# Pair sums of the attention weights on GpSimd: one addition of 2048 columns per step instead of two of 1024

### Which function is being tuned?

```python
def _L0_xattn_ref(q, k, v, Wq, bq, Wk, bk, Wv, bv, Wo, bo, use_causal_mask):
    qh = _split_heads(q @ Wq + bq, B)
    kh = _split_heads(k @ Wk + bk, B)
    vh = _split_heads(v @ Wv + bv, B)
    logits = jnp.einsum('bhqd,bhkd->bhqk', qh, kh) / jnp.sqrt(PROJ_DIM)
    tril = jnp.tril(jnp.ones((S, S)))
    logits = logits + jnp.log(tril * 1e-09 + 1e-09)
    attn = jax.nn.softmax(logits, axis=-1)
    out = jnp.einsum('bhqk,bhkd->bhqd', attn, vh)
    ...
    return out @ Wo + bo

x = x + _L0_xattn_ref(_layernorm(x), ctx_1024, ctx_1024, ...)
x = x + _L0_ffn_ref(_layernorm(x), ...)   # quantized weights and activations, exact gelu
```

### Which lines change?

One `tensor_tensor` of GpSimd covers all four heads of a step. It waits for the exponentials of all four, where the first of the two operations waited for two of them, and it raises the semaphore of the pair sums by 4 once, where each of the two raised it by 2. In the odd blocks the low half of the keys (`low_part(..., 0)`) is now made after all of step 2, where it was made between the two additions of step 2; the low half of the queries (`low_part(..., 1)`) comes after the additions of step 3, as before.

```diff
@@ -709,14 +709,12 @@
                     blk = i * NB + t
                     for p in range(4):
                         pair = blk * 4 + p
-                        for j in (0, 2):
-                            if j == 0:
-                                pool.wait_ge(s_sum, pair + 1)
-                            pool.wait_ge(s_exp, blk * 16 + (p * 4 + j + 4))
-                            pool.tensor_tensor(pair_sum[:, p % 2, j:j + 2, :], probT[:, p % 2, j:j + 2, 0, :], probT[:, p % 2, j:j + 2, 1, :],
-                                               ALU.add).then_inc(s_pre, 2)
-                            if t % 2 == 1 and (p, j) in ((2, 0), (3, 2)):
-                                low_part(i * 2 + (2 + t // 2), 0 if p == 2 else 1)
+                        pool.wait_ge(s_sum, pair + 1)
+                        pool.wait_ge(s_exp, blk * 16 + (p * 4 + 6))
+                        pool.tensor_tensor(pair_sum[:, p % 2, :, :], probT[:, p % 2, :, 0, :], probT[:, p % 2, :, 1, :],
+                                           ALU.add).then_inc(s_pre, 4)
+                        if t % 2 == 1 and p >= 2:
+                            low_part(i * 2 + (2 + t // 2), p - 2)
                         if p == 0:
                             normalise(blk, t, i)
```

### Where does the old version spend its time?

One profiled execution on the slowest core, in us unless ns is written; L12 is line 12 of the kernel. 1 busy time (PEld: TensorE's weight loads), 2 busy tenths in 40 slices (PEclk: granted clock), 3 DMA queues, 4 the chain that ended last, 5 costly groups with the idle time before them and its releaser, 6 DMA issues. The chain is left out here.

```text
span 3839.8 us, 63125 instructions
## 1 busy us (share of the span) xinstructions
PE 3534.3 (92%) x19257; PEld 1360.0 (35%) x19257; DVE 2548.0 (66%) x3962; ACT 2154.4 (56%) x2499; POOL 1664.1 (43%) x817
## 2 busy tenths in 40 slices
PE   5979996999999999999999999996897999979999
PEld 3434442223222222322323232332443444434444
DVE  6766765767767667677676676764774444467776
ACT  4552222466656666666666666664664555556664
POOL 0000001577767777777767777776662111100000
PEclk9989998899999999999999999998998999989999
DMA  5754454123131322313222231323884544466562
GB/s 197 236 192 166 164 180 136 41 77 84 56 82 55 81 72 70 81 56 81 60 74 73 68 81 56 81 69 116 300 281 172 197 185 193 186 272 239 214 245 109
DMA packets 221127, 516.33 MB, mean 134 GB/s; under 512 B 38284, under 2 KB 72332, under 8 KB 194192
## 3 DMA queue, kind: packets, MB, share of 16 engines
q1 hardware_dynamic: 188724, 414.03, 33.5%
q10 hardware_dynamic: 32256, 100.67, 6.8%
HBM read 276.58 MB, written 186.14 MB: 121 GB/s over the span
## 5 line engine op out<-in xcount | busy, mean ns | idle before, releaser
L752 DVE TENSOR_REDUCE p_half_max<-p_scores 128x1 f32<-128x512 f32 x2096 | 1335.4, 685 | 531.5 <-PE p_scores L868 490.2
L716 POOL TENSOR_TENSOR p_pair_sum<-p_probT 128x1024 f32<-128x1024 f32 x512 | 1203.8, 2351 | 557.0 <-ACT p_probT L840 557.0
L840 ACT ACTIVATE p_probT<-p_scoresT 128x1024 f32<-128x1024 f32 x1024 | 1014.1, 1024 | 577.5 <-PE p_scoresT L888 289.0
L868 PE MATMUL p_scores<-p_kq 96*128 96x512 f16 x2096 | 738.8, 391 | 111.4 <-DVE p_half_max L752 40.9
L888 PE MATMUL p_scoresT<-p_kq 106*128 106x512 f16 x2048 | 645.5, 381 | 0.0
L898 PE MATMUL p_acc<-p_probT,p_v 128*32 128x512 f32 x4112 | 516.3, 609 | 0.0
L868 PEld LDWEIGHTS p_scores<-p_kq 96*128 96x128 f16 x2096 | 163.8, 97 | 881.1 <-DVE p_half_max L752 592.9
L1316 PE MATMUL p_acc<-p_hi,all_win 128*128 128x512 f16 x1024 | 389.9, 381 | 12.2 <-POOL p_lo L1221 12.2
L1316 PE MATMUL p_acc<-p_lo,all_win 128*128 128x512 f16 x1024 | 389.7, 381 | 0.0
L1267 DVE TENSOR_REDUCE p_high<-p_g 128x1 f32<-128x2048 f32 x64 | 146.3, 2286 | 246.8 <-ACT p_g L1298 246.8
L1298 ACT ACTIVATE p_g<-p_acc,p_b_in,p_alpha 128x512 f32<-128x512 f32 x256 | 193.7, 777 | 174.3 <-PE p_acc L1316 174.2
(11 more groups left out here) (183 smaller groups left out, 3960.8 us busy)
## 6 DMA issues: line engine op xcount, KB each, us to landing
h_s<-p_g SPq DMA_DIRECT2D x64, 1024.0 KB, 3.9
p_h<-h_s SPq DMA_DIRECT2D x64, 1024.0 KB, 8.1
p_kq<-p_hi_lo SPq DMA_DIRECT2D x396, 128.0 KB, 2.4
p_x<-x SPq DMA_DIRECT2D x35, 1024.0 KB, 8.4
p_ctx<-ctxT SPq DMA_DIRECT2D x33, 1024.0 KB, 5.4
p_oT<-oT_s SPq DMA_DIRECT2D x36, 512.0 KB, 4.7
p_raw<-kT_s SPq DMA_DIRECT2D x34, 512.0 KB, 4.5
p_raw<-qT_s SPq DMA_DIRECT2D x34, 512.0 KB, 5.5
```

The source lines that it names most:

```text
L716: pool.tensor_tensor(pair_sum[:, p % 2, j:j + 2, :], probT[:, p % 2, j:j + 2, 0, :], probT[:, p % 2, j:j + 2, 1, :], ALU.add).then_inc(s_p ...
L752: dve.tensor_reduce(half_max[:, par, j * 4 + n // 2, n % 2:n % 2 + 1], scores[:, u % 2, :], axis=AX.X, op=ALU.max, negate=True).then_inc(s ...
L840: act.activation(probT[:, p % 2, j, :, :], scoresT[:, j % 2, :, :], ACT.Exp).then_inc(s_exp, 1)
L868: pe.matmul(scores[:, u % 2, :], kq[par][0:QK, 1, j, (t % 2 * 4 + qt) * P:(t % 2 * 4 + qt + 1) * P], kq[par][0:QK, 0, j, half * CH:(half + ...
```

### How fast was the old version?

| | before |
|---|---|
| time, median of 3 runs | 3824.17 us |
| time of the profiled execution | 3841.79 us |
| span in the profile | 3839.8 us |
| mean granted clock of TensorE | 0.97 |
| PE busy | 3534.3 us (92%) |
| DVE busy | 2548.0 us (66%) |
| ACT busy | 2154.4 us (56%) |
| POOL busy | 1664.1 us (43%) |
| 1500 to 2100 us of the span: PE, DVE, ACT, POOL busy | 572.16, 419.46, 383.17, 434.27 us |

### What was predicted before the run?

TensorE is busy about 95% of attention, so GpSimd matters only where something waits for it; 35 us at middle reloads plus 6 us at turn's ends, 41 us less a few for fewer instructions, gave 3862 us, range 3832 to 3885 us.

### Did it help?

New time over old: 1.0179, so slower.

| | before | after |
|---|---|---|
| median of the timed runs | 3825.9 us (4 runs) | 3897.41 us (4 runs) |
| lowest and highest | 3823.2, 3831.82 | 3893.24, 3898.42 |
| ratio, 95% interval | | 1.0179, 1.0162 to 1.0197 |
| span of the profiled execution | 3839.8 us | 3894.9 us |
| mean granted clock of TensorE | 0.97 | 0.963 |

The ratio makes the cost about 68 us (0.0179 times 3826); the two medians are 71.5 us apart. The two profiled executions are only 55 us apart, because that of before took 3841.79 us, some 16 us above its median, and that of after 3896.88 us, at its median.

A forecast was written before the change was run, and what follows sets the result against it.

The forecast's parts named there:

- where the delay comes from: Step 3 of odd blocks: late low half moves the kq transfers and the softmax sums queued behind them back by about 2.2 us.
- the step sums: Work after a step's last exponential grows from 2.35 to 4.6 us; sums consumed about 6 us after it, few new stalls.
- fewer operations: Merging removes 256 operations; GpSimd saves perhaps 0.1 us a step, on no path, with the merged addition estimated at 4.6 us.
- the middle reload: Reload of kq in the middle of each turn passes on all of the 2.2 us: 16 times 2.2 is 35 us.
- the reload at the turn's end: Sums came some 1.8 us before the reciprocal, so about 0.4 us is exposed: 16 times 0.4 is 6 us.
- which additions matter: Exposed path placed in step 3 of the odd blocks, where the low half follows the last addition; delay about 2.2 us.
- the sum: Whole kernel: 35 us at middle reloads and 6 us at turn's ends, 41 us slower, less a few us for fewer instructions.

### Why the prediction had the right cause and too small a sum

The main cause of the slowdown is that the reload of the key and query halves starts 2.18 us later, 31 times. GpSimd makes the low half of the queries after the last addition of an odd block; the merged addition ends 4.53 instead of 2.35 us after the last exponential; SyncE's queue starts its reload when the low half is there, and the softmax sums stand behind the reload in that queue. Shown by: all steps merged but the low half made ahead of the addition, 3821.23 us against 3840.05 before; merged in that one step of eight alone, 3906.86 us against 3840.05; two additions in the steps 2 and 3 of the odd blocks and merged everywhere else, 3836.39 against 3834.29. In the kernel after, a middle half turn (from the reload in a turn's middle to that at its end) takes 2.18 us more, and the other half turn 1.6 us more where the clock doesn't fall.

**Right: where the delay comes from.** The prediction named the late low half, the queue behind it and VectorE's wait for the sums, and gave 2.2 us for the delay. It measured 2.18 us at every reload.

**Right: the step sums are no cost.** It said that sums are consumed about 6 us after the last exponential and that few stalls would come of it. In the kernel after, the median is 6.4 us, and TensorE's weight loads waited for a pair sum once in the attention stage; with 192 of 256 steps merged the kernel took the time of before.

**Right in size: nothing is gained by fewer operations.** It took 4.6 us for the merged addition by estimate; it took 4.53, so a step saves 0.17 us of GpSimd, on no path.

**Right in size, and one wait missed: the middle reload.** It gave 16 times 2.2 us, passed on through VectorE's wait for the sums. From the middle reload to the one at the turn's end the median went from 59.62 to 61.80 us, 2.18 us more. But most of this is paid elsewhere. TensorE has come to wait for the halves themselves, 1.7 us behind each of the 16 middle reloads and 27.2 us in all, where it waited behind none of them before; VectorE's waits for the sums behind these reloads grew only from 24.0 to 27.2 us. A turn had 1.5 us of waiting behind its middle reload and has 3.4 now. The forecast of the size didn't depend on which engine waits, as the reciprocal comes 17.6 us behind the reload in both kernels.

**Wrong: the reload at the turn's end, put at 0.4 us each and 6 us in all.** It was sized from one turn, in which the reciprocal came 19.38 us after the reload without a wait, while the queue needs about 17.6. This looked like 1.8 us of slack. But in that turn TensorE had a granted clock of 0.54 from 1552.8 to 1556.5, at the turn's start: 16 matmuls took 3.59 us where the same group takes 1.92. In the six of the 15 half turns that took 60.2 to 60.4 us, with no fall of the clock, the reciprocal came 17.6 to 18.3 us after the reload, so there was little slack, or a short wait already. The shortest of the 15 half turns behind this reload took 60.18 us before and 61.79 after, 1.6 us more, and 15 times 1.6 is 24 us. VectorE's waits for the sums behind these reloads grew from 2.7 to 16.0 us. With 16 times 2.18 for the middle reloads the sum is 59 us, an estimate from these two traces, where the prediction had 41.

**Open: what the clock adds.** The prediction had no term for it. PE has 19257 matmuls in both kernels and was busy 17.2 us longer. Of the stretches of 5 us between 700 and 2640 us, 14 had a granted clock under 0.9 before and 23 after, and the shortfall of clock in them adds up to 16.9 and 29.6 us. This is not a cost of 13 us, as many of the falls in the kernel after stand ahead of a wait and only shorten it; the last section has one. In the profiled pair the lengthened half turns point the other way. 15 times 2.18 and 15 times 1.6 are 57 us, and from the first reload to the last the kernel after took 1870.3 us against 1820.5, 50 us more: the kernel before had the more lengthened half turns, 9 of 15, those behind the reload at a turn's end. Its profiled execution was 16 us above its median, and of 19 other executions of it the fastest, 3825.52 us, had a mean granted clock of 0.973 and the slowest, 3847.3 us, 0.967.

**Incomplete: which additions matter.** It looked at the additions of step 3 alone. With two additions restored in that step alone the kernel still took 3890.56 us against 3840.05 before, ratio 1.0145, because the merged addition of step 2 and the low half of the keys behind it hold GpSimd until after the exponentials of step 3 have begun to arrive; the reload was still 1.5 us late.

**Too small: the sum.** 41 us were forecast and 68 came. The step that failed is the reload at the turn's end, 6 us for some 24, because a fall of the clock was taken for slack. That leaves some 9 us, or 12 of the 71.5 between the medians, for which no run here shows the place; falls of the clock and the spread of the kernel before (3823.2 to 3847.3 us over all its runs) are both large enough.

### What carries over to other kernels?

Before two operations of a lightly used engine are merged, look at what that engine does next in program order and who waits for it: here the merged addition was early enough for its own consumer and 2.2 us late for a neighbour's. A delay handed to a queue that issues in order reaches everything behind it, and each round of a loop pays what its slack doesn't cover: here all 2.18 us behind one reload of a turn and 1.6 of them behind the other. Slack has to be read from many rounds of a loop, by their least, since a round with a fall of the clock shows slack that the others don't have; here 8 of 15 rounds before had one, so that even the median was long.

### What did the runs show that was not expected?

A fall of TensorE's clock can follow a short wait, and can cost nothing. The timeline and the stretches of the kernel after, behind a wait for `kq` (in the second fence: the stretch, its length, busy time and count of PE, PEld, DVE, ACT, POOL, then granted clock, DMA share and GB/s):

```profile
1644.85 1.07 PE L902 MATMUL p_acc_sum<-p_pair_sum,p_ones 128*32 128x512 f32 x8
1647.60 0.60 PE L866 MATMUL p_scores<-p_kq 96*128 96x512 f16 x2 [1.68 <-DMA p_kq<-p_hi_lo]
...
1650.26 1.93 PE L896 MATMUL p_acc<-p_probT,p_v 128*32 128x512 f32 x8
...
1655.68 0.25 DVE L771 RECIPROCAL p_some_recips<-p_some_sums 128x16 f32<-128x16 f32 x1 [0.53 <-DMA p_some_sums<-sums_s]
```

```profile
1647.00:1649.00 2.00, 1.27 (x6) 0.57 (x7) 0.98 (x2) 0.20 (x1) 2.00 (x1) 1.00 0.64 187
1649.00:1652.50 3.50, 3.50 (x18) 1.03 (x20) 1.60 (x3) 1.85 (x2) 1.46 (x1) 0.52 1.00 308
1653.00:1658.00 5.00, 4.70 (x26) 1.32 (x22) 3.90 (x9) 1.98 (x2) 1.30 (x1) 1.00 0.07 13
```

After 1.68 us of idling the granted clock is 0.52 for 3.5 us, that is near the lower level of 1.2 GHz, and eight matmuls take 1.93 instead of 1.07 us. But this half turn took 61.93 us, where the median of its kind is 61.80: VectorE's wait for the sums, 1.8 to 2.4 us behind 13 of the 16 middle reloads, shrank to 0.53 us and took the fall up. Where the fall came behind the wait for the sums, at 908.5 us, the half turn took 63.36.

Not every such wait brings a fall: TensorE waited 1.7 us for `kq` behind all 16 middle reloads, and behind only 2 of those 16 waits did the clock fall within 3 us. Shortly ahead of each of the 18 falls between 760 and 2630 us TensorE had idled, in one gap of 1.3 to 3.7 us. The Trainium skill, page "TensorE: Matmul & The Clock Gate", section "HAM oscillation — how this bites in real kernels", describes a kernel whose waits of about 3 to 5 us for transfers let the clock fall each time; the trace agrees that a fall comes behind idling, but here most waits for `kq`, of 1.7 us, brought none.

A releaser in the profile can be the wrong one. The page puts 379.0 us of GpSimd's idle time in the kernel after down to TensorE's `p_acc_sum`. The merged addition waits for two semaphores, and that of the sums asks only for those of the step before. Here is such an addition, with the exponentials and the sums that end ahead of it:

```profile
1591.06 1.98 ACT L838 ACTIVATE p_probT<-p_scoresT 128x1024 f32<-128x1024 f32 x2 [2.22 <-PE p_scoresT L886]
...
1592.07 1.07 PE L902 MATMUL p_acc_sum<-p_pair_sum,p_ones 128*32 128x512 f32 x8
...
1593.18 4.52 POOL L714 TENSOR_TENSOR p_pair_sum<-p_probT 128x2048 f32<-128x2048 f32 x1 [3.04 <-PE p_acc_sum L902]
```

The exponentials end at 1593.04 and the addition starts 0.14 us later. The sums that end at 1593.14 are one step newer than those it has to wait for. It is ScalarE that ends this idle time, and the page of the kernel before puts the whole 557.0 us down to it.
